# Message passing on a graph: which engine scales the list packs, how their steps are spread over eight slots, and how ranks are counted

## Chip, cores and metric

One core of a Trainium2 chip. The metric is device microseconds (us) of one execution; lower is better. In the text "hot" is TensorE at a granted clock of 1.00 (2.4 GHz) and "cold" at 0.50 (1.2 GHz), the two levels that the rows show.

## What is computed

N = 12,500 nodes of 128 features, E = 412,500 edges sorted by destination (`dst`), each with a weight.

```
h        = relu(concat([x[src] * edge_weight[:, None], x[dst]]) @ W1 + b1)
messages = h @ W2 + b2
out      = zeros.at[dst].add(messages)
result   = layernorm(x + out)
```

## The kernel before

**Tables.** A prologue computes A = x·W1(upper half) and B = x·W1(lower half) + b1 for all nodes and stores them in DRAM. An edge then needs relu(w·A[src] + B[dst]), summed by destination; W2 is applied to sums.

**Two ways to fetch A.** Edges are divided over 35 bodies (k). Each body has eight slots (i) of one *block* of 1024 edges. A block's rows of A come by indirect DMAs on GpSimd (L825), eight per block. Its B rows are spread by TensorE (`spread_window`, L1583) from a window of 64 nodes, VectorE forms w·A + B in eight operations of 128x128 (`pre_hidden`, L1154), ScalarE applies the relu (`hidden`), and TensorE sums by destination (`sum_edges`, L1596) and applies W2 (`messages`, L1606), after which VectorE adds to `sumT` (`add_sums`, L1165).

Each body also handles a *list* of 3840 edges without gathering them. It is sorted in one body ("counts") and used in the next ("consumes"). Sorting puts each edge in a slot of one of 50 kinds, a kind being 256 source nodes: `find_digits` and `find_places` (VectorE), `ranks_before` and `place_loads` (TensorE), each over a slice of four tiles of 128 edges per slot i. The 50 kinds make 13 *packs* of 512 list slots (the last one of 256). For a pack q:

- SyncE loads A's rows as three bf16 parts (`load_pack`, three buffers) and a row of slot numbers (`load_row`, four buffers).
- VectorE makes the one-hots of A (`spread_kinds`, two buffers), ScalarE those of B (`spread_slots`, two buffers, two ACTIVATEs).
- TensorE gathers A (`gather_a`, 24 matmuls into bank 4, one buffer) and B (`gather_b`, 12 matmuls into bank 5, one buffer).
- ScalarE multiplies A by the edge weights (`weigh`, four ACTIVATEs of 128x128, since the weight is one value for each partition and kind), VectorE adds B (`add_slots`, L1340), ScalarE applies the relu (`hidden_slots`) and TensorE scatters (`scatter_slots`, L1687) with a one-hot that VectorE made (`hot_slots`).

**Order.** Every engine runs its own instruction stream in the order of its `body` function; semaphores alone tie them together. Packs go by *steps* j = -2 ... 13: in step j TensorE gathers pack j+1 and scatters pack j-1, VectorE makes the one-hots of pack j+2 and finishes pack j, ScalarE likewise. `pack_steps` (L500) says which steps lie in which slot: none in slot 0, two in each of slots 1 to 5, three in slots 6 and 7. In a slot TensorE does ranks, messages, `spread_window`, the first step, `sum_edges`, the other steps, `place_loads`. VectorE does `find_digits`, `one_hots`, `pre_hidden`, `add_sums`, `find_places`, then its part of the steps; ScalarE does the sums' copies, `hidden`, `spread_one_hots`, then its part. 33 of the 35 bodies consume a list.

The waits that matter below: `gather_a` of a pack waits for `weighed` of the pack before it (L1665), `gather_b` for `slot_z` (L1680), `weigh` for `a_gathered` (L985), `spread_slots` for `b_gathered` two packs back (L978).

Of the kernel before, what the change touches and what calls it, by code (L numbers as in the profile page):

```python
# [29 lines left out]
SPARE = 10240  # L30
# [52 lines left out]
def gnn_kernel(nc, x, src, dst, edge_weight, W1, b1, W2, b2, out):  # L83
# [39 lines left out]
    with ExitStack() as ctx:  # L123
# [113 lines left out]
        digits = in_list_room(2 * SLICE * KINDS // 2).bitcast(BF16).rearrange("p (r t g) -> p r t g", r=2, t=SLICE)  # L237
# [134 lines left out]
        weighed = sem("weighed")  # L372
# [127 lines left out]
        def pack_steps(i):  # L500

            at = [0, 0, 2, 4, 6, 8, 10, 13, 16]
            return range(at[i] - 2, at[i + 1] - 2)
# [23 lines left out]
        def _(sp):  # L529
# [124 lines left out]
            def body(k, counts, consumes, finishes):  # L654
                near = None
                for i in range(TILES):
# [25 lines left out]
                    if consumes:  # L682
# [18 lines left out]
                        for j in pack_steps(i):  # L701
                            if j >= -2 and 4 <= j + 4 < PACKS and j + 4 >= 4:
# [160 lines left out]
        def _(act):  # L863
# [119 lines left out]
            def weigh(k, q):  # L983

                act.wait_ge(a_gathered, k * PACKS - PACKS + q + 1)  # L985
                act.wait_ge(slots_read, k)
                hold(act, list_scattered, k * PACKS - PACKS + q - 2 if q >= 3 else k * PACKS - PACKS)
                for j in range(pack_kinds(q)):
                    last = nc.scalar.activation(slot_hid[:, q % 3, j, :], a_ps[:, j, :], ACT.Copy,  # L989
                                                scale=slot_w[:, 4 * q + j:4 * q + j + 1])  # L990
                last.then_inc(weighed, 1)
# [7 lines left out]
            def body(k, counts, consumes, finishes):  # L999
                for i in range(TILES):  # L1000
# [79 lines left out]
        def _(dve):  # L1080
# [204 lines left out]
            def find_digits(k, i):  # L1285

                n = slice_tiles(i)
                hold(dve, before_ready, k * SLICES + i - 1)
                hold(dve, loaded, k * SLICES + i - 1)
                nc.vector.tensor_tensor(digits[:, i % 2, 0:n, :], kind_ps.unsqueeze(1).broadcast_to((P, n, KINDS)),  # L1290
                                        l_kind[:, i * SLICE:i * SLICE + n].unsqueeze(2).broadcast_to((P, n, KINDS)),
                                        ALU.is_equal).then_inc(digits_ready, 1)

            def find_places(k, i):
# [4 lines left out]
                nc.vector.tensor_tensor(ranks[:, 0:n, :], digits[:, i % 2, 0:n, :], before_ps[:, 0:n, :],  # L1299
# [3 lines left out]
                                        digits[:, i % 2, 0:n, :].unsqueeze(3).broadcast_to((P, n, KINDS, WORDS)),  # L1303
# [9 lines left out]
            def read_slots(k):  # L1313
# [4 lines left out]
                hold(dve, weighed, k * PACKS - PACKS)  # L1318
# [194 lines left out]
        def _(pe):  # L1513
# [100 lines left out]
            def ranks_before(k, i):  # L1614
# [3 lines left out]
                def shifted(slot, n, weights, first, up, last_of=None):  # L1618
                    last = nc.tensor.matmul(before_ps[:, 0:n, :], weights[:, :], digits[:, slot, 0:n, :], start=first,
                                            stop=False, skip_group_check=True)  # L1620
                    for d in range(1, n):
                        to, of = (slice(d, n), slice(0, n - d)) if up else (slice(0, n - d), slice(d, n))
                        last = nc.tensor.matmul(before_ps[:, to, :], ones_bf[:, :], digits[:, slot, of, :], start=False,
                                                stop=False, skip_group_check=True)
                    return last
# [24 lines left out]
            def turn_slots(k):  # L1650

                pe.wait_ge(slots_read, k)
                hold(pe, weighed, k * PACKS - PACKS)
# [5 lines left out]
            def gather_a(k, q):  # L1659
# [5 lines left out]
                hold(pe, weighed, k * PACKS - PACKS + q)  # L1665
# [8 lines left out]
            def gather_b(k, q):  # L1674
# [5 lines left out]
                hold(pe, slot_z, k * PACKS - PACKS + q)  # L1680
# [15 lines left out]
            def finish_list(k):  # L1696
# [3 lines left out]
                hold(pe, slot_z, k * PACKS - PACKS)  # L1700
# [102 lines left out]
```

## Time and profile before

| | us |
|---|---|
| median of 3 runs | 4118.64 (4118.38 to 4128.63) |
| the profiled execution | 4117.14 |
| its span in the trace | 4115.3 |
| mean granted TensorE clock | 0.826 |

The profile shows one execution. "Busy" is the time in which an engine ran instructions. The number in square brackets behind a row of the timeline is the idle time of that engine just before it, and what ended it. Rows that run back to back overlap a little, since an operation drains while the next one starts; so durations in a sequence are taken here from one start to the next.

### The profile page before, as it was taken

The numbers are of one execution on the slowest core, as the hardware profiler recorded it, in microseconds if no ns is written. First come the engines' busy times: TensorE is split into PE (matmuls) and PEld (weight loads), VectorE is DVE, ScalarE is ACT, GpSimd is POOL, SyncE is SP. The second block draws the span as 40 slices with busy tenths as digits, with TensorE's granted clock in tenths as the row PEclk, the third lists the DMA queues.
The fourth block names the chain that finished last, engine by engine and source line by source line (L and its number), as shares of the span: only waits on it lengthen the run. The fifth ranks groups of instructions, "written<-read, shape, count | busy, mean of one in ns | idle before, by whom it ended". The sixth has DMA issues, their size and how long they took to land. (4 is left out here: it accounts for less than half of the span.)

```text
span 4115.3 us, 107058 instructions
## 1 busy us (share of the span) xinstructions
PE 3052.5 (74%) x34321; PEld 2867.8 (70%) x34321; DVE 2531.2 (62%) x7095; ACT 2178.0 (53%) x5496; POOL 2144.8 (52%) x2288
## 2 busy tenths in 40 slices
PE   6557877777777777777777777777777777777874
PEld 5446777677777777777777767767777777776773
DVE  3666566666666665666666666656666666666545
ACT  4545555555555555555555555555555555555556
POOL 4545555555555555555555555555555555555540
PEclk8658888888888888888888888888888888888885
DMA  8666666666666666666666666666666666666644
GB/s 257 188 180 187 177 172 185 181 177 176 168 172 168 173 169 173 175 179 186 172 177 171 172 174 174 168 169 179 181 174 181 186 172 175 177 173 172 180 128 125
DMA packets 941475, 722.41 MB, mean 176 GB/s; under 512 B 205674, under 2 KB 902248, under 8 KB 940961
## 3 DMA queue, kind: packets, MB, share of 16 engines
q1 hardware_dynamic: 867898, 563.59, 49.5%
q0 software_dynamic: 71680, 146.94, 13.1%
q8 instruction: 332, 5.44, 0.6%
q10 hardware_dynamic: 1383, 4.95, 0.3%
q14 instruction: 182, 1.49, 0.1%
HBM read 676.15 MB, written 39.00 MB: 174 GB/s over the span
## 5 line engine op out<-in xcount | busy, mean ns | idle before, releaser
L825 POOL DMA_INDIRECT rows<-A_tab,src_now x2240 | 2127.2, 950 | 1793.2 <-DMA src_now<-col_src 742.1
L1669 PE MATMUL bank<-spare,arrays 128*128 128x128 bf16 x9900 | 765.3, 245 | 710.5 <-ACT spare L989 695.9
L1669 PEld LDWEIGHTS bank<-spare,arrays 128*128 128x128 bf16 x9900 | 693.1, 111 | 763.8 <-issue 628.2
L1602 PE MATMUL bank<-arrays 128*128 128x64 f32 x4480 | 663.8, 311 | 1.5 <-issue 1.0
L1602 PEld LDWEIGHTS bank<-arrays 128*128 128x128 f32 x4480 | 635.7, 226 | 15.9 <-issue 13.4
L957 ACT ACTIVATE arrays<-arrays 128x1024 f32<-128x1024 f32 x280 | 295.8, 1056 | 637.9 <-DVE arrays L1160 624.1
L980 ACT ACTIVATE arrays<-arrays 128x512 bf16<-128x512 bf16 (+1 forms) x429 | 263.0, 613 | 664.6 <-issue 638.0
L1160 DVE SCALAR_TENSOR_TENSOR arrays<-rows,meta_now,bank 128x128 f32<-128x128 f32 x2240 | 601.1, 342 | 3.7 <-PE bank L1592 3.7
L1345 DVE TENSOR_TENSOR spare<-spare,bank 128x512 f32<-128x512 f32 (+1 forms) x429 | 286.2, 667 | 444.7 <-ACT spare L989 440.2
L1692 PE MATMUL bank<-spare 128*128 128x128 f32 x3300 | 537.5, 315 | 0.0
L1692 PEld LDWEIGHTS bank<-spare 128*128 128x128 f32 x3300 | 480.8, 224 | 0.0
L989 ACT ACTIVATE spare<-bank,spare 128x128 f32<-128x128 f32 x1650 | 464.4, 360 | 26.0 <-PE bank L1669 23.6
L1328 DVE TENSOR_SCALAR arrays<-arrays,lane 128x512 bf16<-128x512 bf16 (+1 forms) x858 | 273.2, 363 | 293.8 <-PE bank L1669 289.0
L1683 PE MATMUL bank<-spare,arrays 128*128 128x128 bf16 x4950 | 396.9, 237 | 15.3 <-DVE spare L1345 15.1
L1336 DVE TENSOR_TENSOR spare<-bank,spare 128x512 f32<-128x512 f32 (+1 forms) x429 | 285.2, 665 | 173.7 <-PE bank L1692 173.4
L1683 PEld LDWEIGHTS bank<-spare,arrays 128*128 128x128 bf16 x4950 | 359.9, 108 | 25.5 <-issue 17.5
L1592 PE MATMUL bank<-b_part,spread 64*128 64x128 bf16 x6720 | 281.5, 241 | 36.7 <-DVE arrays L1160 23.1
L975 ACT ACTIVATE arrays<-arrays,lane 128x512 bf16<-128x512 bf16 (+1 forms) x429 | 301.2, 702 | 7.9 <-DMA arrays<-slot_tab 4.8
L1302 DVE TENSOR_TENSOR spare<-arrays,bank 128x1000 bf16<-128x1000 bf16 (+1 forms) x264 | 296.8, 1124 | 0.0
L997 ACT ACTIVATE spare<-spare 128x512 f32<-128x512 f32 (+1 forms) x429 | 267.5, 624 | 38.4 <-DVE spare L1345 38.4
L1592 PEld LDWEIGHTS bank<-b_part,spread 64*128 64x128 bf16 x6720 | 228.1, 107 | 60.0 <-issue 25.8
L1170 DVE TENSOR_TENSOR sumT<-sumT,bank 128x64 f32 x280 | 62.1, 222 | 330.8 <-PE bank L1611 328.4
(156 smaller groups left out, 3410.7 us busy)
## 6 DMA issues: line engine op xcount, KB each, us to landing
spare<-A_tab SPq DMA_DIRECT2D x396, 768.0 KB
arrays<-slot_tab SPq DMA_DIRECT2D x396, 256.0 KB
rows<-A_tab,src_now POOLq DMA_INDIRECT x2240
at_row<-at_tab SPq DMA_DIRECT2D x560, 64.0 KB
b_part<-B_tab SPq DMA_DIRECT2D x560, 48.0 KB
spare<-A_tab SPq DMA_DIRECT2D x66, 192.0 KB
B_tab<-arrays SPq DMA_DIRECT2D x24, 384.0 KB, 2.8
A_tab<-spare SPq DMA_DIRECT2D x24, 384.0 KB, 2.7
```

Source lines behind the costliest of these rows:

```text
L825: nc.gpsimd.indirect_dma_start(out=rows[:, slot, t, :], out_offset=None, in_=A_tab, in_offset=bass.IndirectOffsetOnAxis(ap=src_now[:, slot ...
L957: nc.scalar.activation(here, here, ACT.Relu).then_inc(hid_ready, 1)
L975: nc.scalar.activation(b_apart[:, 0:n], slot_row[:, q % 4, 1, 0:n], ACT.Square, bias=lane[:, 2:3]).then_inc(b_apart_ready, 1)
L989: last = nc.scalar.activation(slot_hid[:, q % 3, j, :], a_ps[:, j, :], ACT.Copy, scale=slot_w[:, 4 * q + j:4 * q + j + 1])
L1160: last = nc.vector.scalar_tensor_tensor(out=hid[:, slot % 2, t, :], in0=rows[:, slot, t, :], scalar=meta_now[:, slot % RING, 1, t:t + 1], ...
L1302: nc.vector.tensor_tensor(load[:, i % 2, 0:n, :, :], digits[:, i % 2, 0:n, :].unsqueeze(3).broadcast_to((P, n, KINDS, WORDS)), word_ps[:, ...
L1345: nc.vector.tensor_tensor(slot_hid[:, q % 3, 0:n, :], slot_hid[:, q % 3, 0:n, :], b_ps[:, 0:n, :], ALU.add).then_inc(slot_z, 1)
L1592: last = nc.tensor.matmul(pre_ps[:, h * HALF + i, :], spread[half, slot % 2, i, :], b_part[half, slot, part, :], start=(part == 0), stop=( ...
L1602: last = nc.tensor.matmul(win_ps[:, 0:WINDOW], hid[:, slot % 2, t, :], onehot[:, slot, t, :], start=(t == 0), stop=(t == TILES - 1))
L1669: last = nc.tensor.matmul(a_ps[:, j, :], a_spread[:, q % 2, c, j * P:(j + 1) * P], a_pack[:, q % 3, 2 * j + c, part, :], start=(c == 0 and ...
L1683: last = nc.tensor.matmul(b_ps[:, j, :], b_spread[:, q % 2, j * P:(j + 1) * P], b_list[:, part, :], start=(part == 0), stop=(part == 2))
L1692: last = nc.tensor.matmul(list_ps, slot_hid[:, q % 3, j, :], slot_hot[:, q % 2, j, :], start=False, stop=False, skip_group_check=True)
```

## The change

- **Scaling moves.** `weigh` on ScalarE is gone. ScalarE's new `copy_b` copies B of a pack from its bank to SBUF in one wide operation (128x512). VectorE's `add_slots` multiplies A (in its bank) by the weight and adds the copied B in one `scalar_tensor_tensor` for each kind, four of 128x128 for a pack, in place of one 128x512 `tensor_tensor`. The bank of B is now free after `b_copied`, the bank of A after `slot_z`.
- **Order in a step.** TensorE: gather B, scatter, gather A (before: gather A, scatter, gather B). ScalarE: relu of pack j-1, copy of B of pack j+1, one-hots of pack j+2. VectorE: `add_slots`, `hot_slots`, then `spread_kinds`.
- **Steps over slots.** One step in slot 0, two in each of slots 1 to 6, three in slot 7.
- **Digits.** `digits` holds a whole list in place of a ring of two slices; `find_digits` waits for nothing, and `ranks_before` takes shifts across slices, so that a slot has five matmuls of up to 200 columns in place of eight of 50 to 200 (the columns add up to 1000 both times for a full slice).

```diff
-SPARE = 10240
+SPARE = 11264
...
-        digits = in_list_room(2 * SLICE * KINDS // 2).bitcast(BF16).rearrange("p (r t g) -> p r t g", r=2, t=SLICE)
+        digits = in_list_room(LIST_TILES * KINDS // 2).bitcast(BF16).rearrange("p (t g) -> p t g", g=KINDS)
...
-            at = [0, 0, 2, 4, 6, 8, 10, 13, 16]
+            at = [0, 1, 3, 5, 7, 9, 11, 13, 16]
             return range(at[i] - 2, at[i + 1] - 2)
...
-            def weigh(k, q):
-                act.wait_ge(a_gathered, k * PACKS - PACKS + q + 1)
-                act.wait_ge(slots_read, k)
+            def copy_b(k, q):
+                act.wait_ge(b_gathered, k * PACKS - PACKS + q + 1)
                 hold(act, list_scattered, k * PACKS - PACKS + q - 2 if q >= 3 else k * PACKS - PACKS)
-                for j in range(pack_kinds(q)):
-                    last = nc.scalar.activation(slot_hid[:, q % 3, j, :], a_ps[:, j, :], ACT.Copy,
-                                                scale=slot_w[:, 4 * q + j:4 * q + j + 1])
-                last.then_inc(weighed, 1)
+                n = pack_kinds(q)
+                nc.scalar.copy(slot_hid[:, q % 3, 0:n, :], b_ps[:, 0:n, :]).then_inc(b_copied, 1)
...
                         for j in pack_steps(i):
+                            if 0 <= j - 1 < PACKS:
+                                hidden_slots(k, j - 1)
+                            if 0 <= j + 1 < PACKS:
+                                copy_b(k, j + 1)
                             if j + 2 < PACKS:
                                 spread_slots(k, j + 2)
-                            if 0 <= j < PACKS:
-                                weigh(k, j)
-                            if 0 <= j - 1 < PACKS:
-                                hidden_slots(k, j - 1)
...
             def add_slots(k, q):
-                n = pack_kinds(q)
-                dve.wait_ge(weighed, k * PACKS - PACKS + q + 1)
-                dve.wait_ge(b_gathered, k * PACKS - PACKS + q + 1)
-                nc.vector.tensor_tensor(slot_hid[:, q % 3, 0:n, :], slot_hid[:, q % 3, 0:n, :], b_ps[:, 0:n, :],
-                                        ALU.add).then_inc(slot_z, 1)
+                dve.wait_ge(a_gathered, k * PACKS - PACKS + q + 1)
+                dve.wait_ge(b_copied, k * PACKS - PACKS + q + 1)
+                for j in range(pack_kinds(q)):
+                    here = slot_hid[:, q % 3, j, :]
+                    last = nc.vector.scalar_tensor_tensor(out=here, in0=a_ps[:, j, :], scalar=slot_w[:, 4 * q + j:4 * q + j + 1],
+                                                          in1=here, op0=ALU.mult, op1=ALU.add)
+                last.then_inc(slot_z, 1)
...
                         for j in pack_steps(i):
+                            if 0 <= j < PACKS:
+                                add_slots(k, j)
+                                hot_slots(k, j)
                             if j + 2 < PACKS:
                                 spread_kinds(k, j + 2)
-                            if 0 <= j < PACKS:
-                                hot_slots(k, j)
-                                add_slots(k, j)
...
+                n, at = slice_tiles(i), i * SLICE
+                def add(weights, to, of, first=False):
+                    return nc.tensor.matmul(before_ps[:, to:n, :], weights[:, :], digits[:, of:of + n - to, :], start=first,
                                             stop=False, skip_group_check=True)
                 hold(pe, ranked, k * SLICES + i)
                 if i > 0:
-                    shifted((i - 1) % 2, slice_tiles(i - 1), after, False, False)
+                    add(after, 0, at - SLICE)
                 pe.wait_ge(digits_ready, k * SLICES + i + 1)
-                shifted(i % 2, slice_tiles(i), upto, i == 0, True).then_inc(before_ready, 1)
+                last = add(upto, 0, at, first=i == 0)
+                for d in range(1, n if i == 0 else SLICE):
+                    last = add(ones_bf, 0, at - SLICE + d) if i > 0 else add(ones_bf, d, 0)
+                last.then_inc(before_ready, 1)
...
             def pack_step(k, j):
                 if 0 <= j + 1 < PACKS:
-                    gather_a(k, j + 1)
+                    gather_b(k, j + 1)
                 if 0 <= j - 1 < PACKS:
                     scatter_slots(k, j - 1)
                 if 0 <= j + 1 < PACKS:
-                    gather_b(k, j + 1)
+                    gather_a(k, j + 1)
```

The waits that name `weighed` on TensorE and VectorE name `slot_z` (for bank 4) or `b_copied` (for bank 5) instead, at the same counts; VectorE's wait before `read_slots` is gone with it. `find_digits` loses its two holds.

## Rows read from the trace of the kernel before

**Rows 1.** The page: busy time of the engines, and the DMA total.

```profile
PE 3052.5 (74%) x34321; PEld 2867.8 (70%) x34321; DVE 2531.2 (62%) x7095; ACT 2178.0 (53%) x5496; POOL 2144.8 (52%) x2288
...
DMA packets 941475, 722.41 MB, mean 176 GB/s; under 512 B 205674, under 2 KB 902248, under 8 KB 940961
```

**Rows 2.** The page: costliest groups (busy, mean ns of one | idle before, releaser).

```profile
L1669 PE MATMUL bank<-spare,arrays 128*128 128x128 bf16 x9900 | 765.3, 245 | 710.5 <-ACT spare L989 695.9
...
L1345 DVE TENSOR_TENSOR spare<-spare,bank 128x512 f32<-128x512 f32 (+1 forms) x429 | 286.2, 667 | 444.7 <-ACT spare L989 440.2
```

**Rows 3.** One line, `turn_slots`: two transposes in each list body, first and last start.

```profile
L1656 PE MATMUL bank<-ident,spare x66: 269/383/422, 286.6 to 3879.7; 128*50 128x128 f32 x66
```

**Rows 4.** Timeline of TensorE (start, us), one ranks matmul for each slot of one body.

```profile
1987.71 0.34 PE L1619 MATMUL bank<-arrays,upto 128*128 128x200 bf16 x1
1995.48 0.25 PE L1619 MATMUL bank<-arrays,upto 128*128 128x200 bf16 x1
...
2075.94 0.20 PE L1619 MATMUL bank<-arrays,upto 128*128 128x100 bf16 x1
...
2092.77 0.37 PE L1619 MATMUL bank<-arrays,upto 128*128 128x200 bf16 x1
...
2100.38 0.34 PE L1619 MATMUL bank<-arrays,upto 128*128 128x200 bf16 x1
```

**Rows 5.** Timeline of TensorE, slots 2 to 5 of that body, and one row of slot 7.

```profile
2015.39 2.72 PE L1669 MATMUL bank<-spare,arrays 128*128 128x128 bf16 x24 [3.44 <-ACT spare L989]
...
2027.58 0.84 PE L1592 MATMUL bank<-b_part,spread 64*128 64x128 bf16 x24
...
2036.18 1.95 PE L1602 MATMUL bank<-arrays 128*128 128x64 f32 x16
2038.33 1.50 PE L1669 MATMUL bank<-spare,arrays 128*128 128x128 bf16 x24 [0.19 <-ACT spare L989]
2039.66 1.11 PE L1692 MATMUL bank<-spare 128*128 128x128 f32 x8
...
2041.28 0.60 PE L1638 MATMUL bank<-spare 128*128 128x250 bf16 x4
...
2042.73 0.84 PE L1592 MATMUL bank<-b_part,spread 64*128 64x128 bf16 x24
2047.00 1.50 PE L1669 MATMUL bank<-spare,arrays 128*128 128x128 bf16 x24 [3.43 <-ACT spare L989]
...
2079.54 1.44 PE L1669 MATMUL bank<-spare,arrays 128*128 128x128 bf16 x12 [2.12 <-ACT spare L989]
```

**Rows 6.** Timeline of ScalarE, from the relu of a block to the scaling of a pack.

```profile
2026.73 1.06 ACT L957 ACTIVATE arrays<-arrays 128x1024 f32<-128x1024 f32 x1 [2.83 <-DVE arrays L1160]
...
2028.60 0.63 ACT L940 ACTIVATE spread<-apart 128x512 bf16<-128x512 bf16 x1 [0.20 <-PE bank L1592]
2029.23 0.70 ACT L975 ACTIVATE arrays<-arrays,lane 128x512 bf16<-128x512 bf16 x1
...
2030.60 1.12 ACT L989 ACTIVATE spare<-bank,spare 128x128 f32<-128x128 f32 x4
```

**Rows 7.** Timeline of VectorE: sums added, first one-hot of a pack, w·A + B of a block.

```profile
2027.78 0.22 DVE L1170 TENSOR_TENSOR sumT<-sumT,bank 128x64 f32 x1 [1.09 <-PE bank L1611]
...
2030.30 0.61 DVE L1328 TENSOR_SCALAR arrays<-arrays,lane 128x512 bf16<-128x512 bf16 x2
...
2039.69 2.15 DVE L1160 SCALAR_TENSOR_TENSOR arrays<-rows,meta_now,bank 128x128 f32<-128x128 f32 x8
```

**Rows 8.** Costliest groups: the operation in w·A + B, and a wide copy from PSUM.

```profile
L1160 DVE SCALAR_TENSOR_TENSOR arrays<-rows,meta_now,bank 128x128 f32<-128x128 f32 x2240 | 601.1, 342 | 3.7 <-PE bank L1592 3.7
...
L875 ACT COPY xT_sb<-bank 128x512 f32<-128x512 f32 (+1 forms) x25 | 14.6, 584 | 0.0
```

**Rows 9.** Stretches (busy of PE, PEld, DVE, ACT, POOL, then PEclk, DMA share, GB/s).

```profile
2041.94:2055.70 13.76, 10.13 (x148) 9.75 (x146) 9.30 (x23) 8.48 (x23) 7.01 (x8) 1.00 0.69 204
...
2104.00:2106.00 2.00, 1.67 (x21) 1.56 (x21) 2.00 (x7) 1.88 (x4) 1.68 (x2) 1.00 1.12 349
...
4010.00:4020.00 10.00, 8.90 (x58) 8.21 (x57) 3.44 (x14) 3.56 (x9) 0.00 (x0) 0.50 0.01 2
```

More of the change, by code:

```diff
@@ L371, in gnn_kernel @@
         b_gathered = sem("b_gathered")
-        weighed = sem("weighed")
+        b_copied = sem("b_copied")
         slot_z = sem("slot_z")
@@ L701, in body @@
                         for j in pack_steps(i):
-                            if j >= -2 and 4 <= j + 4 < PACKS and j + 4 >= 4:
+                            if 4 <= j + 4 < PACKS:
                                 load_row(k, j + 4)
@@ L1287, in find_digits @@
                 n = slice_tiles(i)
-                hold(dve, before_ready, k * SLICES + i - 1)
-                hold(dve, loaded, k * SLICES + i - 1)
-                nc.vector.tensor_tensor(digits[:, i % 2, 0:n, :], kind_ps.unsqueeze(1).broadcast_to((P, n, KINDS)),
+                nc.vector.tensor_tensor(digits[:, i * SLICE:i * SLICE + n, :], kind_ps.unsqueeze(1).broadcast_to((P, n, KINDS)),
                                         l_kind[:, i * SLICE:i * SLICE + n].unsqueeze(2).broadcast_to((P, n, KINDS)),
@@ L1298, in find_places @@
                 hold(dve, placing, (k * SLICES + i) * 2)
-                nc.vector.tensor_tensor(ranks[:, 0:n, :], digits[:, i % 2, 0:n, :], before_ps[:, 0:n, :],
+                nc.vector.tensor_tensor(ranks[:, 0:n, :], digits[:, i * SLICE:i * SLICE + n, :], before_ps[:, 0:n, :],
                                         ALU.mult).then_inc(ranked, 1)
@@ L1302, in find_places @@
                 nc.vector.tensor_tensor(load[:, i % 2, 0:n, :, :],
-                                        digits[:, i % 2, 0:n, :].unsqueeze(3).broadcast_to((P, n, KINDS, WORDS)),
+                                        digits[:, i * SLICE:i * SLICE + n, :].unsqueeze(3).broadcast_to((P, n, KINDS, WORDS)),
                                         word_ps[:, i * SLICE:i * SLICE + n, :].unsqueeze(2)
@@ L1317, in read_slots @@
                 hold(dve, list_scattered, k * PACKS - PACKS)
-                hold(dve, weighed, k * PACKS - PACKS)
                 nc.vector.tensor_copy(slot_meta[:, :, :], load_ps[:, :, 0:2].rearrange("p g w -> p w g"))
@@ L1614, in ranks_before @@
             def ranks_before(k, i):
-                def shifted(slot, n, weights, first, up, last_of=None):
-                    last = nc.tensor.matmul(before_ps[:, 0:n, :], weights[:, :], digits[:, slot, 0:n, :], start=first,
+                n, at = slice_tiles(i), i * SLICE
+                def add(weights, to, of, first=False):
+                    return nc.tensor.matmul(before_ps[:, to:n, :], weights[:, :], digits[:, of:of + n - to, :], start=first,
                                             stop=False, skip_group_check=True)
[L1621 to L1625, printed above, removed]
                 hold(pe, ranked, k * SLICES + i)
                 if i > 0:
-                    shifted((i - 1) % 2, slice_tiles(i - 1), after, False, False)
+                    add(after, 0, at - SLICE)
                 pe.wait_ge(digits_ready, k * SLICES + i + 1)
-                shifted(i % 2, slice_tiles(i), upto, i == 0, True).then_inc(before_ready, 1)
+                last = add(upto, 0, at, first=i == 0)
+                for d in range(1, n if i == 0 else SLICE):
+                    last = add(ones_bf, 0, at - SLICE + d) if i > 0 else add(ones_bf, d, 0)
+                last.then_inc(before_ready, 1)
             def place_loads(k, i):
@@ L1652, in turn_slots @@
                 pe.wait_ge(slots_read, k)
-                hold(pe, weighed, k * PACKS - PACKS)
+                hold(pe, slot_z, k * PACKS - PACKS)
                 pe.sem_inc(go, 1)
@@ L1664, in gather_a @@
                     pe.wait_ge(slots_copied, k)
-                hold(pe, weighed, k * PACKS - PACKS + q)
+                hold(pe, slot_z, k * PACKS - PACKS + q)
                 for j in range(pack_kinds(q)):
@@ L1679, in gather_b @@
                     hold(pe, list_added, k - 1)
-                hold(pe, slot_z, k * PACKS - PACKS + q)
+                hold(pe, b_copied, k * PACKS - PACKS + q)
                 for j in range(pack_kinds(q)):
@@ L1699, in finish_list @@
                 pe.wait_ge(list_diag_ready, k - 1)
-                hold(pe, slot_z, k * PACKS - PACKS)
+                hold(pe, b_copied, k * PACKS - PACKS)
                 nc.tensor.matmul(b_ps[:, 0, :], w2_sb[:, :], list_sum[:, :], start=True, stop=False)
```

## The prediction

> **What bounds the kernel now.** I read the busy line first: TensorE leads with 74%, and no engine is full [rows 1], so waits set the time. The costliest groups say which: before the 24 matmuls that gather A, TensorE sat idle 710.5 us, 695.9 of them until ScalarE had scaled the pack before, and VectorE lost 440.2 us to the same operation [rows 2]. The lists hold nearly the whole time: from the first to the last list body are 3879.7 - 286.6 = 3593.1 us in 32 periods, 112.3 each [rows 3]. One body by its slots [rows 4]: slot 1 takes 1995.48 - 1987.71 = 7.77 us, slots 2 to 6 together 80.46 (11 steps of packs), slot 7 16.83, slot 0 7.61; sum 112.67.
>
> Inside a slot the timeline shows the cause. ScalarE goes from the relu of the block (2026.73) through the block's one-hots to 2029.23, makes the one-hots of B until 2030.60, and only then scales for 1.12 [rows 6]. TensorE meanwhile waits 3.4 us [rows 5]. The wait costs twice: after some of them the 24 matmuls take 2.72 us and not 1.50 [rows 5], at the cold clock. The one slot that stays hot throughout takes 13.76 us [rows 9], though its wait is 3.43 as well [rows 5]; slots 2 to 5 average more.
>
> **A slot of two steps after the change.** Hot durations, start to start [rows 5]: gather A 1.33 (2038.33 to 2039.66); scatter and gather B 1.62 (to 2041.28), which I split as 0.95 and 0.67; place, ranks and messages 1.45 (to 2042.73); window 0.84; `sum_edges` 1.95. TensorE's work is 2 x 2.95 + 1.45 + 0.84 + 1.95 = 10.14 us. The rest is what it waits for.
>
> Take time 0 at the end of the window matmuls, which in slot 3 is 2027.58 + 0.84 = 2028.42 [rows 5]. Gather B starts at once: its bank was copied a step ago. The scatter needs the relu of pack j-1, now first in ScalarE's step: in the old trace that place begins at 2029.23, 0.81 after the window ended, so the relu is done at 1.4 and the scatter at 2.45. Gather A now waits for VectorE's `add_slots` of the pack before. VectorE comes from the sums: `add_sums` starts 0.64 before it, and 2.52 us later (2027.78 to 2030.30, [rows 7]) the steps begin, at 1.88. **The cost of `add_slots`**: no row shows this operation with its first operand in PSUM. The nearest, w·A + B of a block with its other operand in PSUM, takes 2.15 us for eight [rows 7], 0.27 each, so four end after 1.15; the upper bound is four times the unoverlapped mean, 4 x 0.342 = 1.37 [rows 8]; the lower is the wide add that it replaces, 0.67 [rows 2]. I take 1.15, the same form. Gather A then starts at about 3.15 (1.88 + 1.15 + 0.12 for the signal) and ends at 4.5.
>
> Here a rule speaks against the change. The Trainium skill (VectorE: DVE Perf Modes, "The TRN2 errata") says that a fixed latency is paid for each instruction, so that tiles of 512 or more elements are better, and gives 120 + elements cycles for PSUM operands at 0.96 GHz. By it four narrow operations would cost 4 x 248 / 0.96 = 1.03 us and the wide one 0.66. The trace agrees with the direction (0.27 for 128 elements, 0.67 for 512), so the rule moves my sum by 0.1 us a slot; VectorE does pay some 0.5 us more a pack.
>
> From 4.5: `sum_edges` to 6.45, gather B 7.1, scatter 8.05. The second gather A needs `add_slots` of the pack gathered at 4.5, ready at 5.85, so it doesn't wait: 9.4. Place, ranks, messages to 10.85, window to 11.7. w·A + B of the next block is ready in time: after `add_slots` at 5.85 VectorE has one-hots (1.2), digits, block one-hots and 2.15, some 9.95. ScalarE's new copy takes 0.58 by the wide PSUM copy [rows 8] in place of 1.12 and waits for nothing late; bounds 0.5 and 1.12. It lies beside TensorE's scatter, as do the one-hots of B, which are now ready a gather ahead.
>
> So the cycle that sets the slot is: `add_sums`, `find_places`, `add_slots`, gather A, `sum_edges`, gather B, scatter, gather A, place, ranks, messages. In numbers 2.52 + 1.15 + 0.12 + 1.33 + 1.95 + 0.67 + 0.95 + 1.33 + 1.45 + 0.2 for two signals = **11.67 us**, of which TensorE waits 1.5 in two pieces of about 0.8. With waits so short I expect it hot.
>
> **The body.** Slots 2 to 6 hold ten steps: 5 x 11.67 = 58.35 in place of 80.46, **-22.1**. Slot 1 has a second pack to gather, 1.33 + 0.67 and a signal: **+2.1**. Slot 7 keeps three steps, but its last gather no longer waits 2.12 for scaling and its matmuls no longer go cold (1.44 for 12, [rows 5]): **-2.2**. Slot 0 gets step -2, where ScalarE and VectorE wait for the list's first row, stored and loaded again in that slot. TensorE is busy and cold there, and finishes its 16 matmuls late, so I take **+0.5**, with 0 (all behind TensorE) and 2 (the row lands as late as the sums) as ends. Ranks with five matmuls and the same 1000 columns: TensorE goes by columns there, **0**; if the three fixed parts counted, -0.1 a slot at most. `find_digits` had no wait worth a term. SyncE issues the same transfers; each waits for the same gather as before, which still leaves more than two packs ahead of use. Sum -21.7 us a body: 112.7 becomes 91.
>
> Times 33 list bodies: -716 us. Against the profiled execution's own 4117.1 (span 4115.3), 3401; the median of the runs is 1.5 higher, which is nothing here. **Forecast 3400 us.**
>
> GpSimd's gathers are busy 2144.8 us in all [rows 1], and run up to seven blocks ahead: no bound at 3400.
>
> **Rivals.**
> - *VectorE's or ScalarE's longer chain.* VectorE gets 0.5 us a pack more and is on the cycle now. If `add_slots` is 1.37, `find_places` starts later behind a late message, or one stretch in each slot goes cold (2.72 against 1.50), a slot is about 13. 5 x 1.3 x 33 = +215: **3615**. For it: hot slots of 13.76 with VectorE busy 9.30 [rows 9]. Against: its work is then still only 10.
> - *Transfers become the bound.* At the mean of 176 GB/s [rows 1] a body of 112.3 us moves 19.8 MB. At 204 GB/s, the rate of the hot slot [rows 9], this takes 97 us: 6 more than 91, times 33, **3600**. At 176 nothing would be won. Against: 349 GB/s in a short stretch [rows 9], and no gather waits for a load today.
> - *Slower than before: the clock stays cold.* At the end of the kernel TensorE is busy 8.90 of 10 us and yet cold [rows 9], with no long wait. If the denser slots of packs went the same way, TensorE's 10.14 us would take about 18.5 by the ratio of 2.72 to 1.50 and more, the slot 19.5, five of them +39, and the body 112.7 - 21.7 + 39 = 130: **4690**. It decides from the point where more than half of the slots' time is cold (21.7 / 39). Against: the end has no packs, only matmuls of 64 columns in f32 and the window; every dense stretch with packs is hot. The Trainium skill (TensorE: Matmul & The Clock Gate, "The HAM clock gate") says that sustained activity releases the throttle, which would make this rival impossible; the end of this trace doesn't bear that out as it stands, so it keeps a small chance.
> - *The scaling is hidden anyway* (same time): the 696 us would have to be given back by another release at the same moment. Nothing in the timeline is due then.
>
> **How the numbers follow.** My case 0.60; the longer chain 0.24; transfers 0.10; same time 0.02; cold 0.04. My case's own ends: slots at TensorE's 10.14 plus one wait of 0.8 give 3400 - 5 x 0.7 x 33 = 3285; `add_slots` at 1.37 in one place of the cycle and 2 us in slot 0 give 3400 + 36 + 50 = 3486. The range goes on to the longer chain: 3290 to 3640. A measurement of this kernel tells 0.3% from no change: faster 0.94, same 0.02, slower 0.04.
>
> **What would show it.** Right: before L1669 TensorE waits under 1.5 us each time, mostly for VectorE's `add_slots`; slots 2 to 6 near 11.7 us each; granted clock 1.00 in them; the period of the list bodies 91 us; DMA rate near 176 x 4117 / 3400 = 213 GB/s; VectorE's busy total up by about 429 x 0.5 = 210 us, ScalarE's down by about the same. Wrong: a DMA as releaser of gathers, GpSimd without idle time, waits of two us or more behind `find_places`, or PEclk at 0.50 in the slots of packs.

## The result and the profile after

The changed kernel takes 3439.95 us (3432.6 to 3444.84, 4 runs), the kernel before 4123.64 in the same comparison: a ratio of 0.8339, with a 95% interval of 0.8315 to 0.8362. The profiled execution has a span of 3443.0 us at a mean granted clock of 0.882.

The page of the changed kernel: busy time, DMA total, and the groups that answer to [rows 1, 2, 8] (lines are those of the changed kernel: L1665 gathers A, L1688 scatters, L988 is the new copy of B, L1340 the new `add_slots`, L994 the relu of a pack, L1157 w·A + B of a block).

```profile
PE 2763.4 (80%) x33694; PEld 2557.2 (74%) x33694; DVE 2656.3 (77%) x8316; ACT 1976.5 (57%) x4275; POOL 2150.9 (62%) x2288
...
DMA packets 941474, 722.40 MB, mean 210 GB/s; under 512 B 205674, under 2 KB 902248, under 8 KB 940961
...
L1665 PE MATMUL bank<-spare,arrays 128*128 128x128 bf16 x9900 | 626.3, 220 | 43.7 <-DVE spare L1340 41.2
...
L1688 PE MATMUL bank<-spare 128*128 128x128 f32 x3300 | 458.5, 283 | 213.0 <-ACT spare L994 211.0
...
L988 ACT COPY spare<-bank 128x512 f32<-128x512 f32 (+1 forms) x429 | 240.1, 560 | 602.6 <-PE bank L1679 587.6
L1340 DVE SCALAR_TENSOR_TENSOR spare<-bank,spare 128x128 f32<-128x128 f32 x1650 | 464.4, 343 | 154.7 <-PE bank L1665 144.4
```

Read it against [rows 2]: of the 710.5 us that TensorE idled before gather A 43.7 are left, and a new wait of 213.0 stands before the scatter. TensorE's busy time fell by 289 us for the same matmuls (627 fewer of the small ones for ranks): more of them run hot. Its idle time fell by 383 us (4115.3 - 3052.5 = 1062.8 before, 3443.0 - 2763.4 = 679.6 after), so 289 of the 672 us between the spans are less busy time and 383 are shorter waits. VectorE's rose by 125 (178 of it more in `add_slots`, so 0.42 a pack where I said 0.5 and 210 us in all; 53 less elsewhere, which I did not follow), ScalarE's fell by 202.

The timeline of TensorE gives one body by its slots, as [rows 4].

```profile
1952.14 0.37 PE L1617 MATMUL bank<-spare,upto 128*128 128x200 bf16 x1
...
1961.78 0.25 PE L1617 MATMUL bank<-spare,upto 128*128 128x200 bf16 x1
...
2019.82 0.21 PE L1617 MATMUL bank<-spare,upto 128*128 128x100 bf16 x1
...
2035.30 0.35 PE L1617 MATMUL bank<-spare,upto 128*128 128x200 bf16 x1 [3.21 <-DVE spare L1285]
...
2043.74 0.37 PE L1617 MATMUL bank<-spare,after 128*128 128x200 bf16 x1
```

| us | slot 1 | slots 2 to 6 | slot 7 | slot 0 | body |
|---|---|---|---|---|---|
| before | 7.77 | 80.46 | 16.83 | 7.61 | 112.67 |
| forecast | 9.87 | 58.35 | 14.63 | 8.11 | 91.0 |
| after | 9.64 | 58.04 | 15.48 | 8.6 | 91.8 |

(Slot 0 ends at 2043.90, 0.16 behind the row shown last, where the `upto` matmul starts. Slots differ a little from body to body: slot 7 took 14.87 to 15.96 us in six bodies of this stretch of the trace.) One line of the trace gives the whole, as [rows 3]: the transposes of `turn_slots` run from 283.8 to 3224.0, so 32 periods of 91.9 us (112.3 before).

```profile
L1652 PE MATMUL bank<-ident,spare x66: 269/271/421, 283.8 to 3224.0; 128*50 128x128 f32 x66
```

These periods thus give 3593.1 - 2940.2 = 652.9 us of the 672.3 that the spans differ by. Of the rest 2.8 lie before the first of these transposes, and 16.6 behind the last, where the last list body is.

Inside a slot of two steps, the timeline of all compute engines of the changed kernel:

```profile
1974.57 0.84 PE L1588 MATMUL bank<-b_part,spread 64*128 64x128 bf16 x24
1974.77 0.22 DVE L1167 TENSOR_TENSOR sumT<-sumT,bank 128x64 f32 x1 [0.82 <-PE bank L1607]
...
1975.34 0.86 PE L1679 MATMUL bank<-spare,arrays 128*128 128x128 bf16 x12
...
1976.49 0.61 ACT L994 ACTIVATE spare<-spare 128x512 f32<-128x512 f32 x1
...
1977.24 1.13 PE L1688 MATMUL bank<-spare 128*128 128x128 f32 x8 [1.04 <-ACT spare L994]
1977.28 1.12 DVE L1340 SCALAR_TENSOR_TENSOR spare<-bank,spare 128x128 f32<-128x128 f32 x4
...
1978.55 1.50 PE L1665 MATMUL bank<-spare,arrays 128*128 128x128 bf16 x24 [0.17 <-DVE spare L1340]
1979.88 1.95 PE L1598 MATMUL bank<-arrays 128*128 128x64 f32 x16
...
1981.67 0.85 PE L1679 MATMUL bank<-spare,arrays 128*128 128x128 bf16 x12
```

After the window matmuls (end 1975.41) gather B goes at once, the scatter waits 1.04 us for the relu, gather A 0.17 for `add_slots`; `add_slots` takes 1.12 for four. Gather A starts 3.14 us after the window matmuls, where the prediction has 3.15. Over the five slots of this body the wait before the scatter is 0.99 to 1.42 us, that before gather A 0 to 0.49. Over slots 2 to 6 the clock is 1.00 throughout (columns as in [rows 9]):

```profile
1961.78:2019.82 58.04, 51.23 (x708) 48.50 (x707) 51.13 (x150) 37.89 (x85) 37.88 (x41) 1.00 0.81 223
```

### The profile page after: what moved, and what is told of

It reads as the page before. It is cut to its first block, busy times and chain, and to the rows that moved or that the text cites. A ratio compares the mean times of both kernels' runs of the same rounds, so it can differ in the third digit from the quotient of the medians.

```text
span 3443.0 us, 105807 instructions
## 1 busy us (share of the span) xinstructions
PE 2763.4 (80%) x33694; PEld 2557.2 (74%) x33694; DVE 2656.3 (77%) x8316; ACT 1976.5 (57%) x4275; POOL 2150.9 (62%) x2288
## 4 chain that ended last, share of the span: by engine, by line
PE 45%; DVE 24%; issue 18%; ACT 6%; DMA 3%; DVEq 2%; SPq 1%; ACTq 0%; POOL 0%; POOLq 0%
PE bank L1665 13%; PE bank L1598 12%; DVE arrays L1157 7%; PE bank L1688 7%; DVE spare L1340 5%; PE bank L1679 3%; PE bank L1588 3%; PE bank L1634 2%; PE bank L1617 2%; ACT apart L935 2%; DVE spare L1330 2%; DVE arrays L1302 1%; DVE arrays L1294 1%; ACT spare L994 1%; PE bank L1607 1%
## 5 line engine op out<-in xcount | busy, mean ns | idle before, releaser
L1665 PE MATMUL bank<-spare,arrays 128*128 128x128 bf16 x9900 | 626.3, 220 | 43.7 <-DVE spare L1340 41.2
L1665 PEld LDWEIGHTS bank<-spare,arrays 128*128 128x128 bf16 x9900 | 581.5, 98 | 66.9 <-issue 64.3
L1688 PE MATMUL bank<-spare 128*128 128x128 f32 x3300 | 458.5, 283 | 213.0 <-ACT spare L994 211.0
L1598 PE MATMUL bank<-arrays 128*128 128x64 f32 x4480 | 628.0, 300 | 0.9 <-DVE sumT L1167 0.5
L1598 PEld LDWEIGHTS bank<-arrays 128*128 128x128 f32 x4480 | 599.5, 215 | 10.3 <-issue 9.8
L1157 DVE SCALAR_TENSOR_TENSOR arrays<-rows,meta_now,bank 128x128 f32<-128x128 f32 x2240 | 601.4, 342 | 3.8 <-PE bank L1588 3.8
L988 ACT COPY spare<-bank 128x512 f32<-128x512 f32 (+1 forms) x429 | 240.1, 560 | 602.6 <-PE bank L1679 587.6
L1340 DVE SCALAR_TENSOR_TENSOR spare<-bank,spare 128x128 f32<-128x128 f32 x1650 | 464.4, 343 | 154.7 <-PE bank L1665 144.4
L1688 PEld LDWEIGHTS bank<-spare 128*128 128x128 f32 x3300 | 399.7, 192 | 242.2 <-issue 234.3
L1679 PE MATMUL bank<-spare,arrays 128*128 128x128 bf16 x4950 | 364.3, 223 | 0.0
L1679 PEld LDWEIGHTS bank<-spare,arrays 128*128 128x128 bf16 x4950 | 310.1, 101 | 26.1 <-issue 4.3
L1297 DVE TENSOR_TENSOR spare<-spare,bank 128x1000 bf16<-128x1000 bf16 (+1 forms) x264 | 296.7, 1124 | 0.0
L994 ACT ACTIVATE spare<-spare 128x512 f32<-128x512 f32 (+1 forms) x429 | 257.5, 600 | 58.9 <-DVE spare L1340 58.9
L980 ACT ACTIVATE arrays<-arrays 128x512 bf16<-128x512 bf16 (+1 forms) x429 | 263.3, 614 | 13.6
```

The lines of the kernel that those rows point to most:

```text
L1157: last = nc.vector.scalar_tensor_tensor(out=hid[:, slot % 2, t, :], in0=rows[:, slot, t, :], scalar=meta_now[:, slot % RING, 1, t:t + 1], ...
L1297: nc.vector.tensor_tensor(load[:, i % 2, 0:n, :, :], digits[:, i * SLICE:i * SLICE + n, :].unsqueeze(3).broadcast_to((P, n, KINDS, WORDS)) ...
L1340: last = nc.vector.scalar_tensor_tensor(out=here, in0=a_ps[:, j, :], scalar=slot_w[:, 4 * q + j:4 * q + j + 1], in1=here, op0=ALU.mult, op ...
L1598: last = nc.tensor.matmul(win_ps[:, 0:WINDOW], hid[:, slot % 2, t, :], onehot[:, slot, t, :], start=(t == 0), stop=(t == TILES - 1))
L1665: last = nc.tensor.matmul(a_ps[:, j, :], a_spread[:, q % 2, c, j * P:(j + 1) * P], a_pack[:, q % 3, 2 * j + c, part, :], start=(c == 0 and ...
L1679: last = nc.tensor.matmul(b_ps[:, j, :], b_spread[:, q % 2, j * P:(j + 1) * P], b_list[:, part, :], start=(part == 0), stop=(part == 2))
```

## The experiments

Ten kernels, each compared with the kernel before on the same chip (its median there 4117 to 4129 us). "Slot" is a slot of two steps unless said otherwise.

**1. Is it the order or the moved scaling?** Each was run without the other, order_undone with the scaling moved and only TensorE's order as it was, order_alone with the scaling where it was.

order_undone (against the changed kernel):
```diff
             def pack_step(k, j):
                 if 0 <= j + 1 < PACKS:
-                    gather_b(k, j + 1)
+                    gather_a(k, j + 1)
                 if 0 <= j - 1 < PACKS:
                     scatter_slots(k, j - 1)
                 if 0 <= j + 1 < PACKS:
-                    gather_a(k, j + 1)
+                    gather_b(k, j + 1)
```

> The changed kernel with TensorE's old order in a step: gather A, scatter, gather B. My theory (in the first step of a slot gather A can start only 3.15 us after the window matmuls, since add_slots comes after find_places; the new order puts gather B and the scatter into that time): the wait grows by 0.67 + 0.95 = 1.6 us in each of slots 2 to 6, 5 x 1.6 x 33 = +265 us over 3440, so 3700, and more if the wait of 3.1 us makes stretches cold. Rival (the gain lies in moving the scaling off ScalarE alone, the order does nothing): 3440 within 20.

Measured: 4472.55 us, ratio 1.0855 (1.0834 to 1.0877): 1030 us over the changed kernel and slower than the kernel before. The direction was right, the size far off: I had expected 260. The timeline of TensorE and VectorE in one slot says why:

```profile
2057.31 0.43 PE L1606 MATMUL bank<-win_sum,w_sb 128*128 128x64 f32 x2 [1.53 <-ACT fold_count L950]
...
2061.88 2.61 PE L1665 MATMUL bank<-spare,arrays 128*128 128x128 bf16 x24 [3.13 <-DVE spare L1340]
...
2067.36 1.13 DVE L1340 SCALAR_TENSOR_TENSOR spare<-bank,spare 128x128 f32<-128x128 f32 x4 [4.37 <-ACT spare L988]
```

Gather A waits 3.13 us, as worked out (3.15). But the gather behind this wait is cold (2.61 in place of 1.50), and gather B is now the last thing in a step, so ScalarE's copy comes late. VectorE then idles 4.37 us for it before the second add, and ScalarE's one-hots and its copy of the block's sums, in order behind that copy, hold the messages back by 1.53. The next slot takes 2089.14 - 2072.13 = 17.0 us in place of 11.5.

order_alone (against the kernel before):
```diff
-            at = [0, 0, 2, 4, 6, 8, 10, 13, 16]
+            at = [0, 1, 3, 5, 7, 9, 11, 13, 16]
...
                         for j in pack_steps(i):
-                            if j + 2 < PACKS:
-                                spread_slots(k, j + 2)
                             if 0 <= j < PACKS:
                                 weigh(k, j)
                             if 0 <= j - 1 < PACKS:
                                 hidden_slots(k, j - 1)
+                            if j + 2 < PACKS:
+                                spread_slots(k, j + 2)
```

In the same run VectorE has `add_slots`, `hot_slots`, `spread_kinds` in this order, and TensorE gather B, scatter, gather A, as in the changed kernel.

> The kernel before with TensorE's new order in a step, the steps' new order on ScalarE (scale, relu, then one-hots) and on VectorE (add first), and the new spread; scaling stays on ScalarE in four operations, the add on VectorE in one wide one, the digits are the old ones. If the order carries most of the gain: the first gather B of a slot waits for scale and add, 1.88 + 0.67 = 2.6 us after the window matmuls, so a slot is 10.14 + 2.6 + 0.3 = 13 us, hot or with one cold stretch (14.5): 3640 to 3900. Rival (moving the scaling to VectorE carries it, the order little): 4000 or more, near spread_alone's 4094.

Measured: 4160.1 us (7 runs), ratio 1.0083 (1.0060 to 1.0106). The time is in the rival's range and my forecast fell, yet the rival's reason does not stand either: in order_undone the scaling is moved and the kernel is slower still. The order alone carries nothing: this kernel has the new spread too, and lies 66 us above spread_alone, which has only that. With scaling on ScalarE, gather B waits for scale and add, and here they end 3.2 to 3.5 us after the window matmuls, since ScalarE scales only after the block's one-hots; gather B is cold:

```profile
2017.58 1.44 PE L1683 MATMUL bank<-spare,arrays 128*128 128x128 bf16 x12 [3.54 <-DVE spare L1345]
```

As tested, the two parts are one change: either alone leaves a wait of over 3 us in each slot of two steps, together they leave 1.1 to 1.6 in two pieces. One mixture was not run: the scaling moved and the old order on all three engines. order_undone keeps the new order on ScalarE and VectorE, and a part of its loss comes from ScalarE's copy standing ahead of the one-hots, so it is no measure of the moved scaling by itself.

**2. The spread of steps.** One list each way.

spread_undone (the changed kernel) and spread_alone (the kernel before):
```diff
-at = [0, 1, 3, 5, 7, 9, 11, 13, 16]        # spread_undone
+at = [0, 0, 2, 4, 6, 8, 10, 13, 16]
...
-at = [0, 0, 2, 4, 6, 8, 10, 13, 16]        # spread_alone
+at = [0, 1, 3, 5, 7, 9, 11, 13, 16]
```

> The changed kernel with the old spread of steps (0, 2, 2, 2, 2, 2, 3, 3). My theory: a step more in a slot costs TensorE's 2.95 us, one less in slot 1 gives back about 1.9, slot 0 gives back the 0.6 of its step: +0.5 to +1 us a body, 3455 to 3475. Rival (spreading is a main part of the gain): 3550 or more.

> The kernel before with the new spread of steps alone. My theory: each step waits for the scaling of its predecessor wherever it stands, so little: slot 6 loses a step of some 6.4 us and slot 1 gains one of 6 to 7; 4060 to 4130. Rival (spreading is a main part of the gain): under 3950.

Measured: undone 3621.89 us, ratio 0.8784 (0.8735 to 0.8833), 182 us over the changed kernel; alone 4094.01, ratio 0.9945 (0.9923 to 0.9966). So I had the second right and the first wrong: on top of the other parts the spread is worth a quarter of the gain. In spread_undone the body shown takes 99.1 us (the mean of its 32 periods is 97.9). Slots 2 to 5 keep their 11.45, slot 6 costs 2.9 more, TensorE's share of a step, as I said. I missed the rest. Timeline of TensorE in its slots 7 to 1:

```profile
2033.31 2.05 PE L1688 MATMUL bank<-spare 128*128 128x128 f32 x8 [1.86 <-ACT spare L994]
2035.15 1.43 PE L1665 MATMUL bank<-spare,arrays 128*128 128x128 bf16 x12
...
2045.19 0.59 PE L1652 MATMUL bank<-ident,spare 128*50 128x128 f32 x2 [5.21 <-issue]
...
2059.02 3.67 PE L1598 MATMUL bank<-arrays 128*128 128x64 f32 x16
```

Slot 7 takes 19.1 us in place of 15.5, with cold matmuls after a wait of 1.86 and a stop of 5.21 us, not 2.1 to 2.2, at the turn of the loop. And slot 1, with one gather of each kind and not two, stays cold to its end (`sum_edges` 3.67): it takes 11.2 us where two steps take 9.6. In other bodies it takes 9.9 or 10.0 and slot 2 is the longer one; in five of six bodies of this stretch the two together take 22.5 to 23.2 us, in the changed kernel 21.5 to 22.2. There the extra step of the changed kernel costs less than nothing.

**3. The digits.**

digits_undone (against the changed kernel) takes back the ring of two slices, the eight matmuls for ranks and the two holds of `find_digits`; the last:

```diff
                 n = slice_tiles(i)
+                hold(dve, before_ready, k * SLICES + i - 1)
+                hold(dve, loaded, k * SLICES + i - 1)
```

> The changed kernel with the old digits: a ring of two slices, two holds before find_digits, eight matmuls for ranks. My theory: TensorE goes by columns there and the holds wait for nothing late: 3440 within 15. Rival (three fixed parts of a matmul of some 60 ns each on the cycle, 0.2 us a slot): 3440 + 0.2 x 8 x 33 = 3490.

Measured: 3500.54 us, ratio 0.8499 (0.8483 to 0.8516), 60 us over the changed kernel (66 by the two ratios). The size is the rival's, the place isn't: slots 2 to 6 take 58.0 us in both, so the matmuls cost nothing to speak of there. Slot 7 takes 16.9 to 17.6 us in place of 14.9 to 16.0, slot 0 8.9 in place of 8.6. The timeline of VectorE at its end:

```profile
2060.62 0.26 DVE L1315 COPY spare<-bank 128x100 f32<-128x100 f32 x1 [2.92 <-ACT spare L1006]
2065.42 0.32 DVE L1316 TENSOR_REDUCE spare<-bank 128x50 f32<-128x150 f32 x1 [4.54 <-issue]
```

VectorE stops for 4.54 us between two operations of `read_slots` and waits for nothing that the profile shows; TensorE and ScalarE wait behind the second. The changed kernel has the same stop some instructions later, where less hangs on it:

```profile
1938.13 0.18 DVE L1265 CAST bank<-spare 128x30 f32<-128x30 bf16 x1
...
1942.05 0.19 DVE L1267 TENSOR_TENSOR spare<-spare 128x30 f32<-128x30 f32 x1 [3.74 <-issue]
```

**4. What is that stop?** SyncE starts 1.5 MB of pack loads just as the loops turn. late_packs moves them behind the store of the slot table and the four row loads of slot 0; digits_undone_late has the old digits too:

```diff
-                            for q in range(2):
-                                load_pack(k, q, near)
                             sp.wait_ge(slots_copied, k)
...
                             for q in range(4):
                                 load_row(k, q)
+                            for q in range(2):
+                                load_pack(k, q, near)
```

> The changed kernel with SyncE's loads of the list's packs 0 and 1 (1.5 MB) moved from the head of slot 0 to behind the four row loads of slot 0. In the changed kernel VectorE stops for 3.7 us in the middle of prepare_list (L1267) and TensorE for 2.2 us before turn_slots, both with nothing that the profile shows to wait for, right after their loops turn and while these 1.5 MB are under way. Theory A (their next instructions are fetched through the same DMA engines and queue behind the packs): both stops shrink to under 1 us, slot 0 is 2 to 3 us shorter, 3340 to 3375. Theory B (a fetch takes its time whatever else moves): 3440 within 10. Should the packs come late for slot 1, gathers there wait for a DMA, and it is 3440 or more.

> The changed kernel with the old digits and with the late pack loads. The old digits cost 60 us, and the trace put them at VectorE's stop after the loop turns: it stood before the reduction of read_slots (4.5 us, TensorE and ScalarE waiting behind it) and not in the middle of prepare_list, since two semaphore waits fewer or more move the place. If the 60 us are that stop alone and the packs' 1.5 MB cause it: 3366 within 15, the time of late_packs. Rival (matmuls and holds of the old digits cost it): 3366 + 60 = 3425.

Measured: late_packs 3366.25 us, ratio 0.8160 (0.8140 to 0.8180), 74 us under the changed kernel; digits_undone_late 3396.68, ratio 0.8232 (0.8213 to 0.8251). In late_packs no stop is left at L1267 and slot 7 takes 12.2 us, as Theory A has it for VectorE; slot 2 gives back about a us (12.1 to 13.2 in place of 11.9 to 12.1, in most bodies). The stretches of the two kernels at that point differ in the DMA engines' load, 1.08 and 322 GB/s in the changed kernel's stop, 0.28 and 73 in late_packs (first fence the changed kernel, second late_packs):

```profile
1939.00:1942.00 3.00, 0.99 (x4) 0.70 (x4) 0.00 (x0) 0.05 (x1) 2.10 (x3) 0.50 1.08 322
```

```profile
2074.00:2077.00 3.00, 2.15 (x15) 1.49 (x15) 2.96 (x20) 0.78 (x4) 2.39 (x3) 1.00 0.28 73
```

The loads are not the whole cause. The kernel before and add_twice have them in the same place, and VectorE works through that place without a stop (the page of waits has none there in either); in stretches of these two kernels the loads run at a DMA share of 1.06 and 1.04 while VectorE is busy 1.85 of 2.00 and 1.47 of 1.50 us (first fence the kernel before, second add_twice):

```profile
2088.00:2090.00 2.00, 0.00 (x0) 0.00 (x0) 1.85 (x18) 0.55 (x3) 0.76 (x1) 0.84 1.06 333
```

```profile
2102.38:2103.88 1.50, 0.00 (x0) 0.00 (x0) 1.47 (x15) 0.11 (x1) 1.16 (x2) 0.97 1.04 336
```

TensorE's stop before `turn_slots` stays at 2.20 us in late_packs, against the same theory: there it isn't these loads.

digits_undone_late was expected at 3366 or at 3425, and 3397 lies between: the late loads shrink VectorE's stop with the old digits from 139.7 us in all to 40.2, and 30 of the 60 us remain. They lie at the turn of the loop again, slot 7 with 13.6 to 14.0 us against 12.2 to 12.5 in late_packs and slot 0 with 8.9 against 8.6; whether the rest of the stop or the two holds make them, no run tells.

The Trainium skill (Runtime: NRT & Kernel Launch, "Instruction fetch mechanics") says that instructions are fetched by DMA and that a taken branch to a page that isn't loaded forces a fetch before the engine goes on. The place of the stops, right after a loop turns, agrees, and so does the DMA view, which counts two queues of the kind "instruction", q8 and q14: in 25 stops of VectorE in five kernels (the changed kernel, order_undone, order_alone, spread_undone, digits_undone) one packet of q14 moves some 2.0 to 2.5 us before VectorE goes on. Which engine q14 serves the profile doesn't say, and such packets pass in late_packs too, without a stop. So that the stop is a fetch, delayed in some kernels by the loads, is the likely reading and is not shown.

**5. Is `add_slots` on the cycle?**

add_twice (against the changed kernel) does each operation of `add_slots` once more, with an output that nothing reads:

```diff
                 dve.wait_ge(b_copied, k * PACKS - PACKS + q + 1)
                 for j in range(pack_kinds(q)):
+                    nc.vector.scalar_tensor_tensor(out=twice[:, j, :], in0=a_ps[:, j, :], scalar=slot_w[:, 4 * q + j:4 * q + j + 1],
+                                                   in1=slot_hid[:, q % 3, j, :], op0=ALU.mult, op1=ALU.add)
+                for j in range(pack_kinds(q)):
```

> The changed kernel with four more scalar_tensor_tensor of the same form in each add_slots, their output unused: 1.08 us more of VectorE for each pack. My theory (add_slots lies on the slot's cycle once, its second use beside TensorE's work): slots 2 to 6 grow from 11.45 to 12.6 or 12.8, slots 1 and 7 by about 1 each, +7.5 to +8.5 us a body, 3690 to 3720. Rival 1 (TensorE bounds the slot, VectorE has 1.4 us to spare in it): under 3550. Rival 2 (VectorE's sum of work bounds it all): 13 x 1.08 x 33 = +463, 3900.

Measured: 3736.93 us, ratio 0.9062 (0.9038 to 0.9086), 297 over the changed kernel, 9.0 us a body: a little above my range and far from both rivals. So `add_slots` is on the cycle. Slots 2 to 6 vary, 12.4 to 14.5 us: after waits of 1.51 and 0.29 us gather A is cold in some of them (2.71) and hot in others (1.50), which my sum left out. VectorE's stop at the turn is gone here too, so the 297 us are not the price of `add_slots` alone.

**6. Taking the two waits away.** both_early moves the slot's first `add_slots` to just behind `pre_hidden`, and its first `hidden_slots` to just behind `hidden`, and both are left out at their old places; both_early_late has the late loads too.

```diff
                     hidden(s, i)
+                    if consumes and 0 <= pack_steps(i)[0] - 1 < PACKS:
+                        hidden_slots(k, pack_steps(i)[0] - 1)
...
                     pre_hidden(s, i)
+                    if consumes:
+                        for j in list(pack_steps(i))[:1]:
+                            if 0 <= j < PACKS:
+                                add_slots(k, j)
```

> The changed kernel with the slot's first add_slots moved ahead of add_sums and find_places on VectorE, and the slot's first hidden_slots ahead of the block's one-hots on ScalarE. If these two releases (1.2 us before the first scatter, 0.2 to 0.6 before the first gather A) are what keeps a slot above TensorE's 10.14 us, slots 2 to 6 fall from 11.45 to 10.4 or 10.7, and it is 3440 - 0.9 x 5 x 33 = 3290 within 40. Rival (VectorE's 10 us of work plus its waits bounds the slot): 3400 or more.

> The last one together with the late pack loads. If both theories hold, the gains add: 3290 - 80 = 3210 within 50. If only one holds, the time of that one alone.

Measured: both_early 3203.06 us, ratio 0.7757 (0.7737 to 0.7776); both_early_late 3168.1, ratio 0.7681 (0.7655 to 0.7707). both_early is 47 us under the lower end of what I expected, for two reasons. A slot takes 9.89 us, where I had 10.4 to 10.7, all of it TensorE's work, in the stretch of one slot of both_early_late:

```profile
2076.41:2086.30 9.89, 9.89 (x143) 9.65 (x142) 9.81 (x30) 7.52 (x16) 7.45 (x9) 1.00 0.91 231
```

And VectorE's stop in `prepare_list` is all but gone already in both_early (3.5 us in all, 99.3 in the changed kernel), with slot 7 at 11.1 to 13.0 us in place of 14.9 to 16.0; slots 0 and 1 take more. Why it is gone was not tested; the DMA share at its place is 0.52 to 0.66 in the body looked at, the loads run at 1.09 only behind it. So the late loads add 35 us here, not 80, and the total of both_early_late lies in its range (3210 within 50) because one term was too small and the other too large. Waits for row loads in slot 0, which both_early has (142.6 us on ScalarE), and for the windows of blocks, which both_early_late has (115.8 us on VectorE), take back a part. both_early_late leaves no work out and beats both kernels of the case.

## Why the prediction was right, point by point

The forecast was 3400 us, the measured time 3440, inside the range and faster, as said.

- **Bound and cause.** Right: the wait for scaling, which cost TensorE 695.9 us, is gone, and in slots 2 to 6 so are the cold matmuls. The new waits before the scatter (213.0) and gather A (43.7) take 257 us back, and TensorE's busy time gives 289, mostly by matmuls at the higher clock: the cost was paid twice, as the prediction said.
- **The slot, 11.67 us.** Measured 11.45 and 11.6 (58.04 for five). The chain to gather A holds as it was worked out (3.14 us against 3.15), `add_slots` measured 1.12 against 1.15, and add_twice shows that it lies on the cycle. The split of the waits was off: two of about 0.8 were forecast, and they are 0.99 to 1.42 before the scatter (the relu starts 1.08 us after the window matmuls and not 0.81) and 0 to 0.49 before gather A. TensorE's own work, 10.14 in the sum, is 9.89 in a slot without waits. The Trainium skill (VectorE: DVE Perf Modes, "The TRN2 errata") has a fixed part for each operation, and by its figure the four take 1.03, an estimate. The rows agree that narrow operations pay one each: 1.12 for four against 0.67 for one of the same total width.
- **Slot 1, +2.1; measured +1.9.** Right, though spread_undone shows that the step does more than it costs there: it makes TensorE hot.
- **Slot 7, -2.2; measured -1.35, and slot 0, +0.5; measured +1.0.** These are the terms that were mis-sized, together 1.3 us a body, or 44 us. I took the turn of the loop as unchanged. The kernel before has no stop of VectorE in `prepare_list`; the changed kernel has one of 3.74 us, and TensorE waits 3.21 to 3.53 us for the digits behind it (over the run its wait for digits grows from 60.7 to 161.9 us). TensorE's own stop shrank from 4.34 to 2.07 and 2.22, from 125.2 to 63.3 us over the run, which took part of it back. Neither was in the sum. That 44 is so near the forecast's error of 40 is partly luck: slots 1 to 6 came out 0.5 us a body below the sum, and the sum starts from a body of 112.7 us where the mean of the 32 periods is 112.3.
- **Ranks and digits, 0.** Wrong as a whole by 60 us, right as to the matmuls. All of it lies at the turn of the loop, where the edit moves VectorE's stop; with the packs loaded late 30 us of it remain, and their cause is open.
- **Each edit's share.** The prediction put nothing on the spread by itself, only on whole slots. The runs show the order and the moved scaling as one part (neither makes the kernel faster without the other, as tested), the spread as 182 us and the digits as 60 of the gain, each taken from the end state.
- **The rivals.** No longer chain of 13 us a slot, no DMA as releaser of gathers. Transfers ran at 210 GB/s (213 forecast) with 223 in slots 2 to 6. The cold clock did not happen in slots 2 to 6, but order_undone shows how near its price is: behind waits of 3.13 us it is back, and the time goes over that of the kernel before. The Trainium skill (TensorE: Matmul & The Clock Gate, "The HAM clock gate") says that activity releases the throttle; in slots 2 to 6 the trace agrees (busy 51.23 of 58.04 us, clock 1.00). Slot 0 doesn't show it: from 1947.67 to 1955.13 TensorE is busy without a gap at a granted clock of 0.50, and in spread_undone from 2051.56 to 2066.33.

Open: what TensorE's stop of 2.1 to 2.2 us before `turn_slots` is, and why it is 4.3 in the kernel before, 5.2 in spread_undone and up to 5.4 in add_twice. Neither the loads nor the clock tell: during the stop the DMA share is 1.08 in the kernel before (4.34 us) and 0.96 in the changed kernel (2.07), and slot 7 of add_twice ends hot (`sum_edges` 1.95). Open too is why VectorE stops in some of these kernels and not in others with the same loads.

## What to carry to other kernels

- When engines run fixed orders, a move of work and a reorder can each be a loss and together a large gain: work out the slot's cycle for the end state, and put first in each engine's step what another engine waits for.
- A wait of over 3 us on TensorE is here often paid twice, once as idle time and once as cold matmuls after it; look for a way to split one long wait into short ones.
- Look at the turn of a loop for stops with no releaser, and try bulk loads at another place: moving them was worth 74 us here, and 35 where no such stop was left.

## What the runs showed of the hardware

- In the changed kernel and in digits_undone VectorE stops for 3.74 and 4.54 us within some fifteen operations of its loop's turn while 1.5 MB of loads are under way (DMA share 1.08 in the changed kernel), and when the loads are moved the stop is gone in the one (share 0.28) and shorter in the other (139.7 to 40.2 us in all). In the kernel before and in add_twice there is no such stop under the same loads. With the old digits, which have two semaphore waits more in a slot on VectorE, the stop stood 13 operations earlier, and the kernel took 60 us more.
- After waits of 1.51 and 0.29 us TensorE's gather was cold in one slot of add_twice and hot in another; after 1.77 us the kernel before stayed hot, and after 1.86 spread_undone went cold. So a wait's length alone does not tell.
- TensorE without a gap in slot 0 was at a granted clock of 0.50 from 1947.67 to 1955.13 in the changed kernel (`sum_edges` 3.67 us in the next slot 0, 1.95 when hot) and grew hot in slot 1 during the first gathers. In the kernel before it grew hot in slot 1 ahead of any gather, in the window matmuls (the `sum_edges` behind them 2.00), and in spread_undone it was cold through both gathers of slot 1 (2.77 for gather A's 24 matmuls).
